# A graph attention kernel: segment maxima by two scans on two partitions in place of one on 34, and VectorE's additions placed anew

### What does this kernel compute?

```python
# L0: attention over 212,500 edges sorted by dst, two heads of 64
alpha = jnp.sum(q * k, axis=-1) / math.sqrt(CH)
m = jax.ops.segment_max(alpha, dst, num_segments=N)
m = jnp.where(jnp.isfinite(m), m, 0.0)
ex = jnp.exp(alpha - m[dst])
denom = jax.ops.segment_sum(ex, dst, num_segments=N)
a = ex / (denom[dst] + 1e-16)
out_e = (v + e) * a[:, :, None]
out = jax.ops.segment_sum(out_e.reshape(-1, HEADS * CH), dst, num_segments=N)
out = out + x @ Wskip + bskip
# then layer norm, two graph convolutions with a gate per edge, layer norm
```

### What was edited?

The forward scan stays, on 2 partitions. The maximum of the node comes from a second scan, which runs backwards over the result of the first, on the same partitions, with the same row of breaks read one place further. The reversed row of breaks, its store and its load, both reversing copies of ScalarE, the second set of turned maxima, and the step that takes the lesser of two differences go. The fading factor is a difference taken on VectorE ahead of its turn to one partition. VectorE's turn begins with the differences, and its five additions stand between its other steps in another order.

```diff
@@ -761,10 +759,7 @@
         def find_breaks(u):
             dve.wait_ge(before_in, 16)
             us.then(nc.vector.tensor_tensor(node_now, node_now, node_before, ALU.not_equal))
-            us.then(nc.vector.tensor_scalar(node_now, node_now, NEG, None, ALU.mult))
-            now, back = (t.rearrange("p (u k) -> p u k", k=4 * P) for t in (node_now, node_before))
-            us.then(nc.vector.tensor_copy(back[:, :, 1:4 * P], now[:, :, 4 * P - 1:0:-1]))
-            return nc.vector.memset(back[:, :, 0:1], NEG)
+            return nc.vector.tensor_scalar(node_now, node_now, NEG, None, ALU.mult)
 
         def decode(k, i):
             U = Xi[0][:, 0:MAX_TILES]
@@ -918,16 +913,12 @@
     g = [sb(f"g{k}", [P, 4, KE]) for k in range(RING)]
     hot = [sb(f"hot{k}", [P, 4, P]) for k in range(RING)]
     hotT = [sb(f"hotT{k}", [P, 4 * P]) for k in range(2)]
-    BACK = 32
-    ROWS = BACK + HEADS
-    cut = [sb(f"cut{k}", [ROWS, RUN]) for k in range(2)]
+    cut = [sb(f"cut{k}", [HEADS, RUN + 1]) for k in range(2)]
     kk = sb("kk", [P, 4, D])
     score = [sb(f"score{k}", [P, 4, HEADS]) for k in range(4)]
-    best = [sb(f"best{k}", [ROWS, RUN]) for k in range(2)]
-    carry = [sb(f"carry{k}", [HEADS, 1]) for k in range(2)]
-    fore = [sb(f"fore{k}", [HEADS, RUN]) for k in range(2)]
-    minus = sb("minus", [HEADS, HEADS])
-    gap = sb("gap", [P, 4, HEADS])
+    prefix = [sb(f"prefix{k}", [HEADS, RUN]) for k in range(2)]
+    top_ = [sb(f"top{k}", [HEADS, RUN]) for k in range(2)]
+    fade = [sb(f"fade{k}", [HEADS, 1]) for k in range(2)]
     dd = [sb(f"dd{k}", [P, 4, HEADS]) for k in range(2)]
     faded = [sb(f"faded{k}", [1, HEADS]) for k in range(2)]
     alpha = [sb(f"alpha{k}", [P, HEADS]) for k in range(2)]
@@ -970,8 +960,7 @@
         return psA[r % 2][:, 256 * j:256 * j + (VW if j == 0 else HEADS * HW)]
 
     m_slot = psM[:, 0:4 * HEADS].rearrange("p (t h) -> p t h", h=HEADS)
-    m_back = psM[:, 4 * HEADS:8 * HEADS].rearrange("p (t h) -> p t h", h=HEADS)
-    fade_slot = psM[0:1, 8 * HEADS:9 * HEADS]
+    fade_slot = psM[0:1, 4 * HEADS:5 * HEADS]
 
     @block.sync
     def _(sp):
@@ -980,10 +969,8 @@
         def body(q, r):
             if is_loop(q) or q >= 2:
                 sp.wait_ge(scanned, q - 1)
-            for lo, way in ((0, breaks), (BACK, breaks_back)):
-                sp.dma_start(cut[r % 2][lo:lo + HEADS, :], way[bass.ds(q * RUN, RUN)].rearrange("(o d) -> o d", o=1).broadcast_to([HEADS, RUN])).then_inc(cut_in[r % 2], 16)
-
-        sp.wait_ge(zeroed, 1)
+            sp.dma_start(cut[r % 2][:], breaks[bass.ds(q * RUN, RUN + 1)].rearrange("(o d) -> o d", o=1).broadcast_to([HEADS, RUN + 1])).then_inc(cut_in[r % 2], 16)
+
         run_steps(sp, 4, QUADS, body)
 
     @block.gpsimd
@@ -1013,15 +1000,6 @@
                 act.wait_ge(qg_ready, q - 1)
             nc.scalar.copy(hotT[r % 2][:], psT[:]).then_inc(hotT_ready, 1)
 
-        def turned_scores(q, r):
-            act.wait_ge(score_turned, q + 1)
-            nc.scalar.copy(psS[BACK:ROWS, 0:RUN], psS[0:HEADS, RUN - 1::-1]).then_inc(score_back, 1)
-
-        def turned_maxima(q, r):
-            act.wait_ge(scanned, q + 1)
-            used(act, m_ready, q - 1)
-            nc.scalar.copy(fore[r % 2][:], best[r % 2][BACK:ROWS, RUN - 1::-1]).then_inc(fore_ready, 1)
-
         def alphas(q, r):
             act.wait_ge(sum_ready, q + 1)
             nc.scalar.activation(alpha[r % 2][:], sums(r, 0)[:, HEADS * HW:VW], ACT.Copy, bias=1.0, scale=1.0).then_inc(alpha_ready, 1)
@@ -1030,12 +1008,9 @@
             w = wv[r % 2]
             act.wait_ge(dd_ready, q + 1)
             used(act, sum_ready, q - 1)
-            nc.scalar.activation(faded[r % 2][:], fade_slot, ACT.Relu, scale=-1.0).then_inc(fade_cut, 1)
+            nc.scalar.activation(faded[r % 2][:], fade_slot, ACT.Exp)
             nc.scalar.activation(w[:, :, 0:HEADS * HW].rearrange("p t (h w) -> p t h w", h=HEADS)[:, :, :, CH], dd[r % 2][:], ACT.Exp).then_inc(ex_ready, 1)
-            act.wait_ge(fade_cut, q + 1)
-            nc.scalar.activation(faded[r % 2][:], faded[r % 2][:], ACT.Exp, scale=-1.0).then_inc(fade_ready, 1)
             act.wait_ge(ex_ready, q + 1)
-            act.wait_ge(fade_ready, q + 1)
             nc.scalar.activation(w[0:1, 0, HEADS * HW:VW], faded[r % 2][:], ACT.Copy, bias=-1.0, scale=1.0)
             for j in range(4):
                 for h in range(HEADS):
@@ -1048,12 +1023,8 @@
                 alphas(q - 3, (r - 3) % 8)
             if live(q + 2):
                 turned_hot(q + 2, (r + 2) % 8)
-            if live(q - 1):
-                turned_scores(q - 1, (r - 1) % 8)
             if live(q - 2):
                 weights(q - 2, (r - 2) % 8)
-            if live(q - 1):
-                turned_maxima(q - 1, (r - 1) % 8)
             if live(q + 6):
                 take(q + 6, (r + 6) % 8)
 
@@ -1085,24 +1056,20 @@
 
         def turn_scores(q, r):
             pe.wait_ge(score_ready, q + 1)
-            used(pe, scanned, q)
+            used(pe, prefix_ready, q)
             for j in range(4):
                 m = nc.tensor.transpose(psS[0:HEADS, j * P:(j + 1) * P], score[r % 4][:, j, :], c["ident"][:])
             m.then_inc(score_turned, 1)
 
         def turn_back(q, r):
 
-            pe.wait_ge(fore_ready, q + 1)
+            pe.wait_ge(scanned, q + 1)
             used(pe, dd_ready, q)
             used(pe, ex_ready, q)
-            b, f = best[r % 2], fore[r % 2]
-            nc.tensor.matmul(m_slot[:, 0, :], b[0:HEADS, 0:P], c["ident"][0:HEADS, 0:HEADS], start=True, stop=True)
+            nc.tensor.matmul(m_slot[:, 0, :], top_[r % 2][:, 0:P], c["ident"][0:HEADS, 0:HEADS], start=True, stop=True)
             for j in range(1, 4):
-                nc.tensor.transpose(m_slot[:, j, :], b[0:HEADS, j * P:(j + 1) * P], c["ident"][0:HEADS, 0:HEADS])
-            for j in range(4):
-                nc.tensor.transpose(m_back[:, j, :], f[:, j * P:(j + 1) * P], c["ident"][0:HEADS, 0:HEADS])
-            nc.tensor.matmul(fade_slot, carry[r % 2][:], c["ident"][0:HEADS, 0:HEADS], start=True, stop=False)
-            nc.tensor.matmul(fade_slot, f[:, 0:1], minus[:], start=False, stop=True).then_inc(m_ready, 1)
+                nc.tensor.transpose(m_slot[:, j, :], top_[r % 2][:, j * P:(j + 1) * P], c["ident"][0:HEADS, 0:HEADS])
+            nc.tensor.matmul(fade_slot, fade[r % 2][:], c["ident"][0:HEADS, 0:HEADS], start=True, stop=True).then_inc(m_ready, 1)
 
         def sum_up(q, r):
             pe.wait_ge(wv_ready, q + 1)
@@ -1150,25 +1117,26 @@
             nc.vector.tensor_reduce(score[r % 4][:].rearrange("p t h -> p (t h)"), kk[:].rearrange("p t (h d) -> p (t h) d", h=HEADS),
                                     AX.X, ALU.add).then_inc(score_ready, 1)
 
-        def maxima(q, r, twos):
-
-            now, last = best[r % 2], best[(r + 1) % 2]
-            dve.wait_ge(cut_in[r % 2], 32 * twos + 32)
-            used(dve, scanned, q)
+        def prefixes(q, r, twos):
+
+            now, last = prefix[r % 2], prefix[(r + 1) % 2]
+            dve.wait_ge(cut_in[r % 2], 16 * twos + 16)
+            dve.wait_ge(score_turned, q + 1)
             used(dve, m_ready, q - 1)
-            nc.vector.tensor_tensor(carry[r % 2][:], cut[r % 2][0:HEADS, 0:1], last[0:HEADS, RUN - 1:RUN], ALU.add)
-            dve.wait_ge(score_back, q + 1)
-            nc.vector.tensor_tensor_scan(now[:], cut[r % 2][:], psS[0:ROWS, 0:RUN], last[:, RUN - 1:RUN], ALU.add, ALU.max).then_inc(scanned, 1)
+            nc.vector.tensor_tensor_scan(now[:], cut[r % 2][:, 0:RUN], psS[0:HEADS, 0:RUN], last[:, RUN - 1:RUN], ALU.add, ALU.max).then_inc(prefix_ready, 1)
+
+        def maxima(q, r):
+
+            now, last = prefix[r % 2], prefix[(r + 1) % 2]
+            dve.wait_ge(prefix_ready, q + 1)
+            nc.vector.tensor_tensor_scan(top_[r % 2][:, RUN - 1::-1], cut[r % 2][:, RUN:0:-1], now[:, RUN - 1::-1], NEG, ALU.add, ALU.max).then_inc(top_ready, 1)
+            dve.wait_ge(top_ready, q + 1)
+            nc.vector.scalar_tensor_tensor(fade[r % 2][:], cut[r % 2][:, 0:1], last[:, RUN - 1:RUN], top_[r % 2][:, 0:1], ALU.add, ALU.subtract).then_inc(scanned, 1)
 
         def differences(q, r):
             dve.wait_ge(m_ready, q + 1)
             used(dve, ex_ready, q - 1)
-            nc.vector.tensor_tensor(dd[r % 2][:], score[r % 4][:], m_slot, ALU.subtract)
-            nc.vector.tensor_tensor(gap[:], score[r % 4][:], m_back, ALU.subtract).then_inc(gap_ready, 1)
-
-        def lesser(q, r):
-            dve.wait_ge(gap_ready, q + 1)
-            nc.vector.tensor_tensor(dd[r % 2][:], dd[r % 2][:], gap[:], ALU.min).then_inc(dd_ready, 1)
+            nc.vector.tensor_tensor(dd[r % 2][:], score[r % 4][:], m_slot, ALU.subtract).then_inc(dd_ready, 1)
 
         def buckets(q):
             _, bs = nc.values_load_multi_w_load_instructions(brow[0:1, bass.ds(4 * q, 4)], engines=[mybir.EngineType.DVE],
@@ -1192,36 +1160,32 @@
             p, old = (r - 1) % 8, (r - 3) % 8
```

(41 more changed lines are left out.)

### What did one profiled run look like?

One profiled execution on the slowest core, in us unless ns is written; L12 is line 12 of the kernel. 1 busy time (PEld: TensorE's weight loads), 2 busy tenths in 40 slices (PEclk: granted clock), 3 DMA queues, 4 the chain that ended last, 5 costly groups with the idle time before them and its releaser, 6 DMA issues. The chain is left out here.

```text
span 10354.6 us, 150516 instructions
## 1 busy us (share of the span) xinstructions
PE 5312.5 (51%) x31508; PEld 4556.5 (44%) x31509; DVE 7033.8 (68%) x23201; ACT 3456.5 (33%) x10808; POOL 6854.6 (66%) x6988
## 2 busy tenths in 40 slices
PE   4444444446666666666667444444446444444442
PEld 4444434445555555555555333333334333333331
DVE  4877787776766666666666666666664666666666
ACT  1344334435666666666654111111112000000001
POOL 3777777775555565556642777777773777777773
PEclk8666666667988889888887555555557555555555
DMA  6777877773222222222241222222223222222224
GB/s 158 218 232 230 237 233 230 231 221 91 78 78 78 78 79 78 78 78 78 78 78 40 53 53 53 53 53 53 53 53 43 53 53 53 53 53 53 53 53 49
DMA packets 848530, 1013.74 MB, mean 98 GB/s; under 512 B 389818, under 2 KB 680214, under 8 KB 847865
## 3 DMA queue, kind: packets, MB, share of 16 engines
q0 software_dynamic: 276992, 682.58, 26.2%
q1 hardware_dynamic: 514633, 321.44, 10.5%
q10 hardware_dynamic: 56752, 7.85, 0.5%
HBM read 757.74 MB, written 253.64 MB: 98 GB/s over the span
## 5 line engine op out<-in xcount | busy, mean ns | idle before, releaser
L1621 POOL DMA_INDIRECT c_g<-ltab,c_rec x3520 | 3340.8, 949 | 1156.2 <-issue 993.7
L1654 PE MATMUL c_psA<-c_g,c_hot 128*128 128x128 f32 x7040 | 1823.0, 441 | 2666.5 <-DVE c_hot L1699 2666.5
L1654 PEld LDWEIGHTS c_psA<-c_g,c_hot 128*128 128x128 f32 x7040 | 1567.5, 328 | 2921.6 <-DVE acc L1696 2855.8
L1000 POOL DMA_INDIRECT a_g<-kvtab,a_row x1760 | 1799.6, 1022 | 1219.0 <-ACT a_row L1008 783.3
L539 POOL DMA_INDIRECT acc<-kvtab,ks x1664 | 1670.8, 1004 | 506.8 <-issue 500.4
L1674 DVE SCALAR_TENSOR_TENSOR c_junk<-iota,c_rec,regA 128x128 f32<-128x128 f32 x3520 | 1030.0, 348 | 1055.5 <-DMA c_g<-ltab,c_rec 1054.6
L1629 ACT COPY c_rec<-records 128x8 f32 (+1 forms) x880 | 173.0, 197 | 3970.4 <-DVE c_hot L1699 3959.4
L1696 DVE TENSOR_TENSOR acc<-acc,c_psA 128x128 f32 x3520 | 987.5, 281 | 534.3 <-issue 492.5
L1699 DVE TENSOR_SCALAR c_hot<-iota,c_rec,c_gate 128x128 f32<-128x128 f32 x3520 | 1214.6, 346 | 0.0
L1043 ACT ACTIVATE a_wv<-a_g,a_wv 128x64 f32<-128x64 f32 x3520 | 881.1, 332 | 0.0
L612 PE MATMUL e_psT<-ident,e_rec 128*96 128x128 f32 x1664 | 384.3, 392 | 950.7 <-ACT e_rec L562 936.7
(11 more groups left out here) (226 smaller groups left out, 9142.7 us busy)
## 6 DMA issues: line engine op xcount, KB each, us to landing
kvtab<-acc SPq DMA_DIRECT2D x416, 512.0 KB
c_g<-ltab,c_rec POOLq DMA_INDIRECT x3520
e_rec<-in_edge_attr SPq DMA_DIRECT2D x103, 512.0 KB
a_g<-kvtab,a_row POOLq DMA_INDIRECT x1760
acc<-kvtab,ks POOLq DMA_INDIRECT x1664
ltab<-s_trow SPq DMA_DIRECT2D x28, 451.5 KB
kvtab<-n_kv SPq DMA_DIRECT2D x14, 899.5 KB, 4.7
a_cut<-breaks SPq DMA_DIRECT2D x440, 4.0 KB
```

Source lines behind the costliest of these rows:

```text
L1000: nc.gpsimd.indirect_dma_start(out=g[r][:, j, :], out_offset=None, in_=kvtab2, in_offset=bass.IndirectOffsetOnAxis(row[r][:, j:j + 1].bitc ...
L1621: nc.gpsimd.indirect_dma_start(out=g[r][:, j, :], out_offset=None, in_=ltab, in_offset=bass.IndirectOffsetOnAxis(rec[r][:, j, 0:1].bitcast ...
L1654: m = nc.tensor.matmul(psA[r][:, j * D:(j + 1) * D], hot[r % 2][:, j, :], g[r][:, j, 0:D], start=True, stop=True)
```

### How fast was the old version?

| | |
|---|---|
| time, median of 3 | 10,346.58 us (10,345.83 to 10,365.82) |
| profiled execution: time; span | 10,356.51 us; 10,354.6 us |
| VectorE, GpSimd, TensorE, ScalarE busy, whole span | 68%, 66%, 51%, 33% |
| attention: first and last load of a row of breaks | 2,370.7 and 5,373.2 us |

### What did the forecast say?

VectorE was to bound attention, except at half clock: four turns of 5.95 us and one of 7.0 make 6.16, so (6.82 - 6.16) x 440 saves 290 us. Forecast 10,050 us, range 9,950 to 10,180.

### Did it help?

Run time went down by 3.8%.

The changed kernel takes 9,964.6 us (median of 4 runs, 9,955.6 to 9,968.1) against 10,348.5 us: a ratio of 0.962, with a 95% interval of 0.961 to 0.964. That is 384 us, or 0.87 us for each of the 440 turns.

The account below looks back on a forecast made before the run.

Parts of the forecast that it names:

- The loop would be 5.4 us: Attention's loop between ScalarE and TensorE, undisturbed: 6.42 us less score copy 0.50, small ScalarE step 0.1, six transposes 0.4.
- the small ScalarE step: One small ScalarE operation leaving attention's loop between ScalarE and TensorE, put at 0.1 us a turn.
- VectorE becomes the limit: In attention, VectorE at 5.9 to 6.0 us a turn exceeds the ScalarE and TensorE loop, about 5.4, and GpSimd, about 5.0.
- VectorE's turn would be 5.9 to 6.0 us: VectorE's busy 4.75 us per attention turn loses about 0.25, gains a scan of 1.27 and a subtraction of 0.15.
- the three small operations that go: Small VectorE operations removed from each attention turn, credited with about 0.25 us together.
- The tiny subtraction: A new VectorE operation in each attention turn, put at 0.15 us.
- The added scan: The second VectorE scan in each attention turn, put at 1.27 us.
- The differences would find their maxima ready: At the head of VectorE's turn, no wait: an addition and the one-hot, 0.8 us, stand between scan and differences.
- One turn in five at 7.0 us, at half clock: In attention, the ScalarE and TensorE loop still sets turns at half clock, about 7.0 us instead of 8.3.
- A second scan, run backwards, might cost double: Strongest way to slower: backward SBUF scan at 2.6 us, turn 7.3, kernel near 10,540 us; chance of slower 0.05.
- A reversing copy and a store less in the pass before: The pass before attention loses these two operations, put at a few microseconds.

### Why was the prediction right, and what it left to luck?

The time forecast was 10,050 us, within 9,950 to 10,180; measured were 9,965 us. The direction and the mechanism held, one term was too large, one wait was taken for nothing, and one assumption had no ground. Below, a turn at full clock is one through which the granted clock of TensorE was 1.00, taken from 3,000 to 4,800 us of each trace.

**The main cause** of the 384 us is that ScalarE's copy of the scores, one more of its steps and five small products of TensorE left a loop between ScalarE and TensorE that set the turn, while the granted clock of TensorE stayed where it was, at 0.91 against 0.90. In turns at full clock the turn fell from 6.41 to 5.68 us. With a copy of the same size put back on ScalarE in the changed kernel those turns rose to 6.13 us and the kernel to 10,074 us. With the score copy alone taken out of the kernel before they fell to 5.97 us (only 13 turns), and with the second copy and four transposes out as well to 5.67 us (60 turns). What these two did to the time is told below.

**The second part is the order of VectorE's turn.** It counts only once the loop is short. With the changed scans and the old order the kernel took 10,091 us: by the times about 257 us come with the scans and 127 us from the order on top of them. But the clock was 0.77 in that run. In turns at full clock the old order gave 6.20 us, so of the 0.73 us the shortened loop alone gave 0.21, and the order on top of it 0.52, because VectorE's own turn in the old order is 6.00 us where nothing waits. In the kernel before, where VectorE idled about 2 us of a turn, the new order alone gave 10,357 us, nothing.

**The loop would be 5.4 us.** Right, though five of ten small products of TensorE went, and not six of eleven as the prediction counted. Link by link, at full clock, the loop lost 0.51 us for the score copy (forecast 0.50), 0.18 for the small ScalarE step (forecast 0.1) and 0.30 for the products (forecast 0.4). The last two errors cancel, which was luck. With the second scan left out, so that VectorE had 1.2 us less to do, the full-clock turn was 5.48 us on average, and 5.44 in most of them.

**VectorE becomes the limit.** Right, but barely: it is busy 935 of 1,000 us, and yet those 1.2 us less of work brought a full-clock turn of only 0.20 us less. Its own turn is 5.49 us where nothing waits, and the loop 5.44. This is also why the new order counts: once VectorE sets the turn, what goes in waiting for the result of the operation ahead is lost. Additions between product and reduction and between the scans save 0.11 us each, and keeping the second and third addition apart saves 0.23 us.

**VectorE's turn would be 5.9 to 6.0 us.** This is the step that was mis-sized: it is 5.49 us where nothing waits, 5.68 us on average at full clock, and 5.54 us of busy time on average (1,684.8 us in 304 turns). I credited 0.25 us for the three small operations that go; their durations are 0.16, 0.155 and 0.145, together 0.46 us. And the durations of a turn now overlap by 0.72 us (6.26 us of mean durations against 5.54 busy), where before it was 0.58 (5.33 against 4.75). 0.21 and 0.14 make 0.35 of the 0.38 us between the busy time forecast, 5.92, and the one measured. The tiny subtraction took 0.21 us where 0.15 was assumed. The added scan was right: 1.21 us against 1.27 assumed. The Trainium skill, in "DVE: opcode table, instruction layouts, handler registers and perf-mode slots", section "Datapath and trigger behaviour", says that the built-in scan runs at half throughput; the trace agrees roughly, with 1.21 us for a scan of 512 elements against 0.69 us for a product of 512.

**The differences would find their maxima ready**, since 0.8 us of other work stands between the scan and them. They did in 98 of the 235 turns at full clock. In the other 137 they started 0.24 us late on average. This wait was put at nothing, and it is most of what separates 5.49 from 5.68 us. It made the miss smaller: forecast were 5.95 us for four turns in five, and 5.68 were measured at full clock.

**One turn in five at 7.0 us, at half clock.** The sum came out: 28 of 303 turns had a mean clock of 0.6 or less and took 7.16 us, 40 lay between and took 6.55, and the loss was 0.25 us a turn against the 0.21 forecast. But that the share of such turns would stay was assumed, and the experiments show that it need not. The kernel before without the score copy had its loop shortened by 0.44 us at full clock and took 10,350 us, the time of before, because the mean granted clock fell from 0.90 to 0.71. Shortened further, with the new order, it took 10,361 us at a clock of 0.75. The changed kernel stayed at 0.91, and neither it nor any other run shows why. So that the loop's gain came out in the time at all was in part luck.

**A second scan, run backwards, might cost double.** It does not: 1,205 ns against 1,261 ns for the forward one, which reads the scores from PSUM. Nor does the number of partitions matter: the scan on 34 took 1,272 ns.

**A reversing copy and a store less in the pass before** were put at a few microseconds: attention's first scan starts 5 us earlier.

### What carries over to other kernels?

Find the loop that sets a turn and price it link by link; an operation that leaves it is worth its step, in turns at the same clock and down to the next limit. On an engine with time to spare, another order of the same work changed nothing here. Once an engine has no idle time left, put an independent operation between each pair that depend on each other: 0.1 to 0.2 us each time here. And where TensorE is in the loop, do not take the time of one experiment for the worth of a link: compare turns at the same granted clock, since the clock alone can hide a real gain of 0.4 us a turn or add to it.

### What did the runs show of the hardware that was not expected?

- Four kernels all settled at a mean turn of 6.83 us (6.827 to 6.831) and at 10,349 to 10,361 us: the kernel before, the same with the new order, without the score copy, and without copies and back transposes in the new order. Their clocks were 0.90, 0.75, 0.71 and 0.75, and their full-clock turns 6.41 us in the first and 5.97 in the third, while the two with the new order had none. In the two with the new order, turn and clock repeated together, and the clock fell and rose once in each turn. Shortening the loop then bought nothing. Five others with much the same work in TensorE ran at 5.55 to 6.52 us.
- One program can change between such patterns as it runs: with the changed scans and the old order the stage began at a clock of 0.90 and turns of 6.17 us, and went on at 0.77 and 6.40 us. Its four runs lay at about 10,049 and 10,135 us.
- Adding a copy of 0.54 us on ScalarE to the changed kernel and taking 1.2 us of VectorE work from it both raised the clock from 0.91 to 0.98. More or less work is not what it follows in these runs.
- In slices of 2 us the granted clock was 0.50 or 1.00 in three slices of four or more in seven of the nine kernels, with the values between where it changed. In the two that put the new order on one scan it changed twice in each turn, and over half of the slices lay between. While it fell again and again in the kernel before, TensorE, weight loads included, was never idle for longer than 1.7 us. The Trainium skill, in "TensorE: Matmul & The Clock Gate", section "What's actually happening", says that a gate sets one of two levels, 1.2 or 2.4 GHz, by how busy the engine has been. The two levels agree with the slices; which pattern of work gets which level, no run here tells.
